# Linear attention and product-key experts: leaving out state work in the first and last eight tiles

### What does this kernel compute?

```python
def step(carry, inp):                       # one chunk of 128 rows
    S_kv, z = carry
    sqi, ski, vi = inp                      # elu(x @ w.T) + 1 for q and k; v
    A = jnp.einsum('bid,bjd->bij', sqi, ski) * mask
    num = jnp.einsum('bij,bje->bie', A, vi) + jnp.einsum('bid,bde->bie', sqi, S_kv)
    den = A.sum(-1) + jnp.einsum('bid,bd->bi', sqi, z)
    out = num / jnp.clip(den, EPS, None)[..., None]
    S_kv = S_kv + jnp.einsum('bcd,bce->bde', ski, vi)
    z = z + ski.sum(axis=1)
    return ((S_kv, z), out)
...
output = g * memory_output + (1.0 - g) * local_output      # memory_output = a_mem / norm
x = x + _layernorm(attention(_layernorm(x)))
# dense part: silu(x @ W_up.T) @ W_down.T; experts: 4 heads choose 8 of 1024 each by two sets of keys
x = x + _layernorm(dense(_layernorm(x)) + experts(_layernorm(x)))
```

### What was edited?

For tiles 0 to 7 the product of the queries with the state (which is zero) is left out, and the product with v starts the accumulation. For tiles 120 to 127 the two transposes of the keys, ScalarE's copy of them, the product with v and VectorE's addition to the state are left out. The waits follow: those on the copied keys and on the state end with tile 119, and VectorE waits in every step until TensorE has turned the normed tile of the step before. One semaphore that nothing waits for is gone.

```diff
+        KEPT = TILES - BATCH
...
                     pe.wait_ge(s_v_ready, t[3] + 1)
-                    product(num_ps, DC, lambda c: sig[:, t[3] % 2, c, :], lambda c: state[:, seq_of(t[3]), c, :], stop=False).then_inc(s_num_state_in_psum, 1)
+                    if t[3] >= BATCH:
+                        product(num_ps, DC, lambda c: sig[:, t[3] % 2, c, :], lambda c: state[:, seq_of(t[3]), c, :], stop=False)
                     wait(pe, s_hidden_0_ready, t[3] - 1)
                     product(mem_ps, DC, lambda c: sig[:, t[3] % 2, c, :], lambda c: mem_x[:, c, :]).then_inc(s_mem_in_psum, 1)
                     pe.wait_ge(s_v_ready, t[3] + 1)
                     pe.wait_ge(s_scores_masked, t[3] + 1)
-                    nc.tensor.matmul(num_ps, at[:, :], v_one[:, :], start=False, stop=True).then_inc(s_num_in_psum, 1)
-                    for c in range(DC):
-                        last = nc.tensor.transpose(sk_ps[:, c * P:(c + 1) * P], sig[:, t[3] % 2, DC + c, :], ident[:, :])
-                    last.then_inc(s_sk_in_psum, 1)
+                    nc.tensor.matmul(num_ps, at[:, :], v_one[:, :], start=t[3] < BATCH, stop=True).then_inc(s_num_in_psum, 1)
+                    if t[3] < KEPT:
+                        for c in range(DC):
+                            last = nc.tensor.transpose(sk_ps[:, c * P:(c + 1) * P], sig[:, t[3] % 2, DC + c, :], ident[:, :])
+                        last.then_inc(s_sk_in_psum, 1)
...
-                    wait(pe, s_sk_ready, t[2])
+                    wait(pe, s_sk_ready, t[2], KEPT)
                     turn(t_ps, xn1).then_inc(s_xn1T_in_psum, 1)
                 if t[3] is not None:
-                    pe.wait_ge(s_sk_ready, t[3] + 1)
                     pe.wait_ge(s_mix_memory_part, t[3] + 1)
-                    for c in range(DC):
-                        last = nc.tensor.matmul(ds_ps[:, c, :], sk_nat[:, c * P:(c + 1) * P], v_one[:, :], start=True, stop=True)
-                    last.then_inc(s_state_add_in_psum, 1)
+                    if t[3] < KEPT:
+                        pe.wait_ge(s_sk_ready, t[3] + 1)
+                        for c in range(DC):
+                            last = nc.tensor.matmul(ds_ps[:, c, :], sk_nat[:, c * P:(c + 1) * P], v_one[:, :], start=True, stop=True)
+                        last.then_inc(s_state_add_in_psum, 1)
...
-                    wait(pe, s_state_ready, t[4] + 2, TILES)
+                    wait(pe, s_state_ready, t[4] + 2, KEPT)
...
-                    act.wait_ge(s_sk_in_psum, t[3] + 1)
-                    nc.scalar.copy(sk_nat[:, :], sk_ps).then_inc(s_sk_ready, 1)
+                    if t[3] < KEPT:
+                        act.wait_ge(s_sk_in_psum, t[3] + 1)
+                        nc.scalar.copy(sk_nat[:, :], sk_ps).then_inc(s_sk_ready, 1)
...
                     if not steady:
                         wait(dve, s_xn1T_in_psum, t[2])
+                    wait(dve, s_xn1T_in_psum, t[2])
                     normed(xn1[:, :], x_in[:, t[2] % SLOTS, :], LN_X, t[2] % 2).then_inc(s_xn1_ready, 1)
...
-                    dve.wait_ge(s_state_add_in_psum, t[3] + 1)
-                    nc.vector.tensor_tensor(state[:, seq_of(t[3]), :, :], state[:, seq_of(t[3]), :, :], ds_ps, ALU.add).then_inc(s_state_ready, 1)
+                    if t[3] < KEPT:
+                        dve.wait_ge(s_state_add_in_psum, t[3] + 1)
+                        nc.vector.tensor_tensor(state[:, seq_of(t[3]), :, :], state[:, seq_of(t[3]), :, :], ds_ps, ALU.add).then_inc(s_state_ready, 1)
```

More of the change, by code:

```diff
@@ L197, in sandwich_kernel @@
         s_mem_in_psum = sem("mem_in_psum")
-        s_num_state_in_psum = sem("num_state_in_psum")
         s_num_in_psum = sem("num_in_psum")
```

### What did one profiled run look like?

How to read it: one execution, slowest core, us unless ns; L and a number is a source line. 1 busy time by engine, 2 the same in 40 slices (tenths; PEclk the granted TensorE clock), 3 DMA queues, 4 the chain that set the end, 5 groups by cost and what they waited for, 6 DMA issues and landing times.

```text
span 3063.8 us, 48516 instructions
## 1 busy us (share of the span) xinstructions
PE 3018.3 (99%) x16506; PEld 2460.5 (80%) x16506; DVE 2174.2 (71%) x5644; ACT 2625.7 (86%) x4114; POOL 1822.3 (59%) x2455
## 2 busy tenths in 40 slices
PE   6999999999999999999999999999999999999997
PEld 5788888888888888888888888888888888888886
DVE  4767767776776777777677767767777776777774
ACT  3888888888888888888888888888888888888885
POOL 2665566566556656655665665566566556656653
PEclk8999999999999999999999999999999999999999
DMA  3344344334434433443443344344344434434443
GB/s 91 72 86 80 76 82 83 75 77 86 80 76 81 84 74 77 86 80 76 82 83 74 77 85 80 76 82 84 73 78 85 80 76 82 84 73 78 85 76 71
DMA packets 96201, 244.17 MB, mean 80 GB/s; under 512 B 8659, under 2 KB 46548, under 8 KB 95956
## 3 DMA queue, kind: packets, MB, share of 16 engines
q0 software_dynamic: 53248, 201.34, 36.5%
q1 hardware_dynamic: 42708, 39.73, 4.3%
HBM read 22.94 MB, written 16.78 MB: 13 GB/s over the span
## 4 chain that ended last, share of the span: by engine, by line
PE 96%; DMA 1%; issue 1%; POOL 0%; ACT 0%; SPq 0%; DVE 0%; POOLq 0%; DVEq 0%
PE banks L510 84%; PE banks L559 4%; PE banks L583 2%; PE banks L515 2%; PE banks L545 2%; PE banks L587 2%; PE banks L547 1%; DMA wexp<-wexp 1%; DMA sums<-in_L_ffn_keys_dram 0%; SPq L344 0%; POOL sums L400 0%; PE banks L494 0%; PE banks L501 0%; PE banks L479 0%; POOL rstd L386 0%
## 5 line engine op out<-in xcount | busy, mean ns | idle before, releaser
L400 POOL TENSOR_TENSOR sums<-scores 128x1024 f32<-128x1024 f32 x512 | 1076.7, 2218 | 389.6 <-ACT scores L632 389.6
L510 PEld LDWEIGHTS banks<-xn2T,wupT 128*128 128x128 f32 x4096 | 477.3, 192 | 9.2 <-DVE state L841 2.7
L510 PE MATMUL banks<-deT,xn2T 128*128 128x512 f32 x1024 | 481.3, 592 | 0.0
L510 PE MATMUL banks<-xn2T,wupT 128*128 128x128 f32 x4096 | 478.2, 275 | 1.9 <-DVE state L841 1.9
L510 PE MATMUL banks<-wdownT,hT 128*128 128x256 f32 x2048 | 465.3, 380 | 0.0
L510 PE MATMUL banks<-ue,gT 128*128 128x256 f32 x2048 | 462.9, 379 | 0.0
L510 PEld LDWEIGHTS banks<-wdownT,hT 128*128 128x128 f32 x2048 | 390.9, 191 | 53.9 <-issue 0.5
L510 PEld LDWEIGHTS banks<-ue,gT 128*128 128x128 f32 x2048 | 389.1, 190 | 53.8 <-issue 0.5
L386 POOL TENSOR_TENSOR rstd<-var_eps,minus_half 128x1 f32<-128x1 f32 x512 | 330.0, 702 | 60.7 <-DVE var_eps L823 42.3
L412 POOL TENSOR_TENSOR cprob<-cmask,cdif 128x112 f32<-128x112 f32 x128 | 65.9, 515 | 408.7 <-DVE cmask L746 408.7
L510 PEld LDWEIGHTS banks<-deT,xn2T 128*128 128x128 f32 x1024 | 184.7, 190 | 129.5 <-issue 122.9
(11 more groups left out here) (140 smaller groups left out, 7288.7 us busy)
## 6 DMA issues: line engine op xcount, KB each, us to landing
wexp<-wexp POOLq DMA_DIRECT2D x128, 1024.0 KB, 7.9
wexp<-wexp POOLq DMA_DIRECT2D x128, 512.0 KB, 4.8
x_in<-_attn_hidden_states_dram SPq DMA_DIRECT2D x128, 128.0 KB, 2.1
out_dram<-x_out SPq DMA_DIRECT2D x128, 128.0 KB, 1.7
wexp<-in_L_ffn_W_up_dram SPq DMA_DIRECT2D x1, 1024.0 KB, 8.2
prob<-in_L_ffn_down_embed_dram SPq DMA_DIRECT2D x1, 1024.0 KB, 10.7
ue<-in_L_ffn_up_embed_dram SPq DMA_DIRECT2D x1, 1024.0 KB, 12.9
wexp<-in_L_ffn_W_down_dram SPq DMA_DIRECT2D x1, 1024.0 KB, 12.6
```

Of the source, the lines that this page charges most:

```text
L400: return nc.gpsimd.tensor_tensor(sums[:, k, :, :], scores[:, k, 0:XIN].unsqueeze(2).broadcast_to([P, XIN, NKEYS]), scores[:, HEADS + k, :] ...
L510: last = nc.tensor.matmul(out, lhs(c), rhs(c), start=(start and c == 0), stop=(stop and c == chunks - 1))
```

### How fast was the old version?

| | before |
|---|---|
| median of 3 runs | 3063.93 us |
| profiled execution's own time | 3065.58 us |
| its span in the profile | 3063.8 us |
| TensorE matmuls busy | 3018.3 us, 99% |
| ScalarE busy | 2625.7 us, 86% |
| VectorE busy | 2174.2 us, 71% |
| GpSimd busy | 1822.3 us, 59% |
| mean granted clock of TensorE | 0.994 of full speed |
| chain that ended last: share of TensorE | 96% |
| DMA of L408 (512 KB, the second of the two sums), issue to landing | 4.8 us |
| DMA of L440 (1024 KB, the first), issue to landing | 7.9 us |

### What was predicted before the run?

TensorE, its matmuls busy 99% of the span, was taken to bound the kernel. Savings of 8.7 + 0.9 + 0.5 + 4.4 = 14.5 us gave 3049.5 us, between 3046.5 and 3053.5.

### Did it help?

The kernel needs nearly the same time, 0.43% less.

The changed kernel takes 3051.14 us (median of 6 runs, 3049.49 to 3051.74), the kernel before 3063.99 us (6 runs, 3062.81 to 3065.80): a ratio of 0.9957 with a 95% interval of 0.9944 to 0.997, 12.85 us less, and by the interval 9.2 to 17.2 us less. The forecast of 3049.5 us was 1.6 us too low and the time lies in its range. The profiled execution of the changed kernel took 3049.49 us.

The account below looks back on a forecast made before the run.

Parts of the forecast that it names:

- the last eight tiles: Last eight tiles, in full steps: key transposes (0.22 us) and product of keys and v (0.87 us) left out save 8.7 us.
- tiles 3 to 7: Five tiles after the fill: leaving out the product with the state saves 0.87 us each, 4.4 us.
- TensorE's own time in full steps: Full steps: TensorE's matmuls follow without a gap, so what leaves it leaves the time, unless another engine becomes last.
- The wait that VectorE got in every step: VectorE, every step: it asks for something TensorE did in the step before, so it is free.
- The room behind the sum of the experts' weights: Second sum lands 4.8 us after issue, at 2868.1; its reader, 1.09 us earlier, starts at 2868.98, leaving 0.9 us.
- The way to a slower kernel: Expert sums land too late in 13 shortened full steps, clock falls costing 1.7 us each: 3071.5 us; slower: 0.02.
- the fill: Tiles 0 to 2 without the state product: 0.9 us saved for the first, 0 and 0.5 for the next two.

### Why was the prediction right, and where one step of it missed?

The forecast was 14.5 us off 3063.9 us: 8.7 for the last eight tiles, 4.4 for tiles 3 to 7, and 1.4 for tiles 0 to 2, which pass while the pipeline fills. Measured were 12.85 us (ratio 0.9957, 0.9944 to 0.997). The timed runs alone do not tell 14.5 from 12.85 us, as their interval goes from 9.2 to 17.2 us; the traces do.

**Main cause: TensorE's own time in full steps.** In the traces the full steps with less state work are 4.35 + 8.56 = 12.9 us shorter in all, which is the whole of the measured 12.85 us. TensorE is busy 99% of the span before and has no gap in a full step, so each product or pair of transposes left out shortens the step by the time from its start to the next one's. That was read right, and it is shown three ways. In the changed kernel's trace a full step takes 23.31 us with all its state work, as before, 22.44 us with the product with the state left out (0.87 less), and 22.22 us with transposes and product left out (1.09 less). When the last 64 tiles instead of the last eight left out the transposes, the copy, the product and the addition (and so the later state), the traced stretch from the seventh step to the last full one fell by 69.1 us, against 64 x 1.09 = 69.8. And when the same 64 tiles left out only ScalarE's copy and VectorE's addition, and TensorE kept its part, the time stayed: 3065.18 beside 3065.75 us (ratio 0.9987 to 1.0006). The wait that VectorE got in every step costs nothing either: steps that keep their state work still take 23.31 us with it.

**The last eight tiles** were put at 8.7 us. With their part of the change alone the kernel took 3055.24 beside 3065.2 us (6.1 to 13.2 us less, by the ratio's interval of 0.9957 to 0.998), and in the changed kernel's trace the stretch that holds them fell by 8.56 us.

**Tiles 3 to 7** were put at 4.4 us; the trace has 4.35. With the first eight tiles' part alone the kernel took 3061.33 beside 3065.2 us, 3.9 us less.

**The room behind the sum of the experts' weights** was put at 0.9 us: a DMA of 4.8 us ends before its reader even if that starts 1.09 us earlier. In the changed kernel's late steps it held throughout, by chance in part. The 4.8 us are a median: in the trace before, 9 of the 128 landings took over 5.7 us, which is all the room that a shortened late step has, and the longest took 6.6 us. In one execution with only the last eight tiles shortened the DMA landed 6.3 and 6.9 us after its issue in two neighbouring steps; TensorE waited 0.47 and 1.08 us, and the stretch with the last tiles gave 6.6 us instead of 8.56. In 64 shortened steps of another execution it waited once, for 0.5 us. The way to a slower kernel, in which all 13 shortened full steps wait and lose the clock, did not come about: few steps waited, and behind the two waits the granted clock stayed at 1.00.

**The step that missed: the fill.** For the product with the state left out while the pipeline fills I counted 0.9 us for tile 0, 0 for tile 1 and 0.5 for tile 2. With these three products alone left out the kernel took 3065.96 beside 3065.2 us (2.1 us less to 3.4 more by the interval), and the fill takes 60.95 us on average of the three traces without them (60.40 to 61.68) instead of 59.96 of four with them (59.58 to 60.23): 1.0 us more instead of 1.4 less. Tile 0's saving is real, 0.65 us at the sixth step's routing product when it is left out alone. Tile 2's is not there: in place of its product TensorE waits 0.85 us for ScalarE's hT, and its next product starts 1.56 us behind the sigmas, where it is 1.47 to 1.64 us with the product. And tile 1's step ends in a wait for VectorE's xn2, which hangs on GpSimd's and VectorE's own work and not on the product (14.37 us from GpSimd's first sum of the step to TensorE's transposes, with the product and without); leaving the product out lengthens this wait from 1.72 to 2.05 us, and right after it TensorE's granted clock is 0.63, 0.59 and 0.54 in the three traces, where it is 1.00 in the five that have tile 1's product, one of them with tile 0's left out. The same matmuls then take 3.15 to 3.67 us instead of 2.03. By the Trainium skill, "TensorE: Matmul & The Clock Gate", Part 1, "What's actually happening", half rate is the default state and activity releases it; these traces agree, in that less work before the same place is what goes with the lower level. In the sum the fill's 1.4 us is thus the term that was wrong, in size and in sign. I had looked at waits in the fill only as places where a saving is lost, and not as places where it can be turned into a loss.

**What stays open.** Setup, untouched by the change, took 36.28 to 39.89 us up to the first tile's transposes in the eight traces, and the drain 52.7 to 55.4 us. So one execution of each kernel differs by up to some 3 us for no reason of its code: the profiled spans differ by 16.0 us where the medians differ by 12.85. Why setup has these two values was not tried. Nor was it tried whether the length of the wait or the sum of the work before it makes the clock fall, as tile 1's product changes both, or whether leaving out that product alone is enough. Why some landings of the DMA take up to 6.9 us is open too.

### What carries over to other kernels?

In a stretch where one engine has no gaps, price a piece left out from the start of its row to the start of the next row, times the number of full steps, and check by one subtraction that the next engine's result is still early enough, with the longest time on record for that result and not the median alone. In the steps that fill a pipeline, ask for each piece what TensorE waits for next: where that wait does not hang on the piece, leaving the piece out only lengthens the wait, and here it cost the clock of the work that followed. Where a piece is worth leaving out only because its operand is zero, leave it out in the full steps and weigh the filling ones by a trace of each.

### What did the runs show of the hardware that was not expected?

- TensorE's granted clock fell after a wait of 2.05 us, behind steps that had lost one product of 0.87 us, and did not after 1.72 us with the product in place: three traces of three against five of five. Shorter waits in full steps, of 0.47 and 1.08 us, left it at 1.00. The sixth step's first 18 or 19 matmuls took 1.1 to 1.6 us longer.
- The accumulating DMA of 512 KB lands 4.7 to 4.8 us after its issue in the median, but in each of the eight traces the longest is 6.4 to 6.9 us, and the long ones come mostly in two or three neighbouring steps (9 of 128 over 5.7 us in the kernel before), with nothing in the program different from the steps around them.
- Setup code that is the same in all kernels took 36.3 to 36.9 us in four traces and 38.8 to 39.9 us in four others.
